# Moving the transposes of the shifts one step later in a three-bank schedule

### What does this kernel compute?

```python
xn = _layernorm(x, axis=-1)                    # x: (32, 512, 256) f32
# attention
q, k, v = per-head projections of xn           # (b, 16, 512, 16)
scores = einsum('bhqk,bhsk->bhqs', q, k) / 4   # causal: later keys are -inf
attn = softmax(scores, axis=-1)
att = einsum('hdv,bhsv->bsd', o_w, einsum('bhqs,bhsk->bhqk', attn, v))
# channel mix
x_prev = xn shifted by one token
xr = mu_r * xn + (1 - mu_r) * x_prev
xk = mu_k * xn + (1 - mu_k) * x_prev
ffn = sigmoid(xr @ W_r.T) * (square(relu(xk @ W_k.T)) @ W_v.T)
out = x + att + ffn
```

### What was edited?

Later transposes, negations and transfers.

Three tables change and no function. TensorE's `"s"` entries move from steps 0, 5, 10 and 15 to 1, 6, 11 and 16, there ahead of what those steps had. ScalarE's negations move to steps 2, 7, 12 and 17, and the transfers of `"shift"` stand right behind them (for parts 1 and 2 that is one step later than before; for 3 and 0 the step is the same). As banks are given by the order of the entries, the order (`"s"`, `"k"` 1) becomes (`"k"` 1, `"s"`) and (`"s"`, `"ot"` 2, `"ot"` 3, `"kf"` 1) becomes (`"ot"` 2, `"ot"` 3, `"s"`, `"kf"` 1), and so on, and the banks change with it.

```diff
--- before.py
+++ after.py
@@ -71,43 +71,40 @@
     lot_of = [n for n, (a, z) in enumerate(LOTS) for _ in range(a, z)]
 
     PE_WORK = {
-        0: [("s", 1, 0), ("k", 1, 1)],
-        1: [("v", 0, 1)],
+        0: [("k", 1, 1)],
+        1: [("s", 1, 0), ("v", 0, 1)],
         2: [("kf", 0, 1)],
         3: [("ot", 0, -1), ("ot", 1, -1)],
         4: [("v", 1, 1)],
-        5: [("s", 2, 0), ("ot", 2, -1), ("ot", 3, -1)],
-        6: [("kf", 1, 1)],
+        5: [("ot", 2, -1), ("ot", 3, -1)],
+        6: [("s", 2, 0), ("kf", 1, 1)],
         7: [("oc", 0, -1), ("oc", 1, -1)],
         9: [("r", 0, 1)],
-        10: [("s", 3, 0), ("op", 0, -1)],
-        11: [("r", 1, 1)],
+        10: [("op", 0, -1)],
+        11: [("s", 3, 0), ("r", 1, 1)],
         12: [("wv", 0, 1)],
         13: [("xT", 0, 2), ("xT", 1, 2)],
         14: [("wv", 1, 1)],
-        15: [("s", 0, 1)],
-        16: [("op", 1, -1)],
+        16: [("s", 0, 1), ("op", 1, -1)],
         17: [("q", 0, 2)],
         18: [("q", 1, 2)],
         19: [("k", 0, 2)],
     }
     ACT_WORK = {
         0: [("k", 0, 1)],
-        1: [("s", 1, 0), ("k", 1, 1), ("shift", 1, 0)],
-        2: [("copy", 3, -1), ("v", 0, 1)],
+        1: [("k", 1, 1)],
+        2: [("s", 1, 0), ("shift", 1, 0), ("copy", 3, -1), ("v", 0, 1)],
         3: [("kf", 0, 1)],
         5: [("v", 1, 1), ("hi_r", 0, 1)],
-        6: [("s", 2, 0), ("hi_r", 1, 1), ("shift", 2, 0)],
-        7: [("copy", 0, 0), ("kf", 1, 1)],
+        6: [("hi_r", 1, 1)],
+        7: [("s", 2, 0), ("shift", 2, 0), ("copy", 0, 0), ("kf", 1, 1)],
         8: [("oc", 0, -1), ("oc", 1, -1)],
         9: [("square", 0, 1)],
         10: [("r", 0, 1), ("square", 1, 1)],
-        11: [("s", 3, 0)],
-        12: [("shift", 3, 0), ("copy", 1, 0), ("r", 1, 1)],
+        12: [("s", 3, 0), ("shift", 3, 0), ("copy", 1, 0), ("r", 1, 1)],
         14: [("xT", 0, 2)],
         15: [("xT", 1, 2)],
-        16: [("s", 0, 1)],
-        17: [("shift", 0, 1), ("copy", 2, 0)],
+        17: [("s", 0, 1), ("shift", 0, 1), ("copy", 2, 0)],
         18: [("q", 0, 2), ("hi_k", 0, 2)],
         19: [("q", 1, 2), ("hi_k", 1, 2)],
     }
```

### What does the profiler show before the change?

One profiled execution on the slowest core, in us unless ns is written; L12 is line 12 of the kernel. 1 busy time (PEld: TensorE's weight loads), 2 busy tenths in 40 slices (PEclk: granted clock), 3 DMA queues, 4 the chain that ended last, 5 costly groups with the idle time before them and its releaser, 6 DMA issues.

```text
span 1832.9 us, 39182 instructions
## 1 busy us (share of the span) xinstructions
PE 1715.6 (94%) x13568; PEld 1122.9 (61%) x13568; DVE 1406.4 (77%) x5195; ACT 1124.8 (61%) x1608; POOL 994.1 (54%) x1518
## 2 busy tenths in 40 slices
PE   4899999999999999999999999999999999999986
PEld 3556666666666666666666666666666666666644
DVE  4778788777888777887777878877878777788761
ACT  3466666666666666666666666666666666666642
POOL 6456555556555556545556655555655555655521
PEclk9899999999999999999999999999999999999986
DMA  4322233321233331233332223332123333123300
GB/s 132 83 53 53 71 93 94 94 78 48 68 89 94 93 90 49 63 79 94 94 94 59 60 71 94 93 94 72 48 69 94 94 93 85 49 67 82 82 13 24
DMA packets 68355, 139.70 MB, mean 76 GB/s; under 512 B 7744, under 2 KB 42688, under 8 KB 68160
## 3 DMA queue, kind: packets, MB, share of 16 engines
q1 hardware_dynamic: 65856, 136.15, 28.9%
q10 hardware_dynamic: 2304, 1.05, 0.2%
HBM read 18.61 MB, written 16.78 MB: 19 GB/s over the span
## 4 chain that ended last, share of the span: by engine, by line
PE 85%; DVE 8%; ACT 4%; POOL 1%; issue 1%; DMA 0%; POOLq 0%; ACTq 0%; DVEq 0%
PE bank L585 39%; PE attn L656 16%; PE top L617 13%; PE score L634 10%; DVE top L546 5%; ACT probs L452 4%; PE bank L699 3%; PE bank L681 2%; DVE split_b L482 1%; DVE split_a L478 1%; DVE maxes L546 1%; PE bank L714 1%; POOL rows L316 0%; DMA x_in<-x 0%; POOL q_stack L380 0%
## 5 line engine op out<-in xcount | busy, mean ns | idle before, releaser
L546 DVE CUSTOM_DVE_ANT_0 top<-top,causal 128x512 f32<-128x512 f32 (+3 forms) x2048 | 949.9, 521 | 370.6 <-PE top L617 368.4
L452 ACT ACTIVATE probs<-score 128x1024 f32<-128x1024 f32 x640 | 658.0, 1028 | 432.7 <-PE attn L656 266.9
L355 POOL TENSOR_SCALAR_AFFINE_SELECT probs<-probs 128x256 f32<-128x256 f32 (+1 forms) x896 | 415.2, 478 | 783.7 <-ACT probs L452 779.5
L617 PE MATMUL top<-k_stack,q_stack 63*128 63x512 f32 (+3 forms) x2048 | 358.9, 377 | 12.7 <-DVE maxes L546 7.1
L656 PE MATMUL attn<-probs,v_ones 128*17 128x512 f32 (+3 forms) x4096 | 355.1, 442 | 1.0 <-POOL probs L355 1.0
L634 PE MATMUL score<-q_stack,k_stack 64*128 64x512 f32 (+3 forms) x2048 | 287.8, 330 | 32.0 <-ACT probs L452 31.9
L617 PEld LDWEIGHTS top<-k_stack,q_stack 63*128 63x128 f32 x2048 | 181.6, 186 | 191.5 <-issue 93.5
L546 DVE DVE_READ_ACCUMULATOR2_ANT maxes<- 128x1 f32 x2048 | 289.4, 141 | 0.0
L634 PEld LDWEIGHTS score<-q_stack,k_stack 64*128 64x128 f32 x2048 | 181.3, 188 | 56.1 <-ACT probs L452 32.4
L656 PEld LDWEIGHTS attn<-probs,v_ones 128*17 128x17 f32 x4096 | 81.5, 96 | 137.0 <-issue 77.7
L585 PE MATMUL bank<-xs,w_q 128*128 128x512 f32 x384 | 109.6, 423 | 9.1 <-POOL xs L320 9.1
(11 more groups left out here) (77 smaller groups left out, 2053.3 us busy)
## 6 DMA issues: line engine op xcount, KB each, us to landing
q_stack<-split_a SPq DMA_DIRECT2D x192, 256.0 KB, 4.5
k_stack<-split_b SPq DMA_DIRECT2D x192, 256.0 KB, 6.2
x_in<-x SPq DMA_DIRECT2D x32, 512.0 KB, 3.7
out<-total SPq DMA_DIRECT2D x32, 512.0 KB, 2.9
q_stack<-shifts ACTq DMA_DIRECT2D x128, 8.0 KB
probs<-wq_t SPq DMA_DIRECT2D x1, 256.0 KB, 4.1
probs<-wk_t SPq DMA_DIRECT2D x1, 256.0 KB, 4.3
probs<-wv_t SPq DMA_DIRECT2D x1, 256.0 KB, 4.1
```

The source lines that it names most:

```text
L355: ins = nc.gpsimd.affine_select(out=view, in_=view, compare_op=ALU.is_ge, fill=0.0, base=0, pattern=[[0, view.shape[1]], [1, P]], channel_ ...
L452: nc.scalar.activation(probs[:, j % NPB, :, :], score[:, :, :], ACT.Exp).then_inc(exp_done, 1)
L546: ins = nc.vector.tensor_tensor_reduce(out=part, in0=part, in1=causal[:, SEQ - keys:SEQ], scale=1.0, scalar=LOWEST, op0=ALU.add, op1=ALU.m ...
L617: ins = nc.tensor.matmul(top[u][:, at:at + keys], qs[rows_of, at_pair, tile * P:(tile + 1) * P], ks[rows_of, at_pair, 0:keys], start=True, ...
```

### What were the times without the change?

| | |
|---|---|
| time, median of 3 runs | 1828.01 us (1827.47 to 1836.78) |
| time of the profiled execution | 1834.64 us, span 1832.9 us |
| TensorE matmul (PE) busy | 1715.6 us, 94% of the span |
| VectorE (DVE) busy | 1406.4 us, 77% |
| ScalarE (ACT) busy | 1124.8 us, 61% |
| GpSimd (POOL) busy | 994.1 us, 54% |
| chain that ended last, by engine | PE 85%, DVE 8%, ACT 4%, POOL 1% |
| mean granted TensorE clock | 0.983 of full speed |

### Did it help?

Change in run time: +0.91%.

The changed kernel took 1848.74 us (median of 4 runs, 1844.43 to 1850.24) against 1830.49 us for the kernel before, run beside it: a ratio of 1.0091, 95% interval 1.0057 to 1.0126. It is about 18 us slower. The profiled execution after has a span of 1846.3 us and a mean granted clock of 0.987 (0.983 before), so TensorE's clock did not cause the loss. The execution profiled before took 1834.64 us, above its median, so the two spans lie 13 us apart and not 18.

The account below looks back on a forecast made before the run. The prediction took TensorE, stopped by the rotation of three banks, to bound the kernel where the change acts. It summed 1828 + 32 (loss in step 6) - 12.5 (gain in step 0) to about 1847 us, range 1829 to 1862.

Parts of the forecast that it names:

- What bounds the kernel there: Where the change acts: TensorE bounds the kernel, stopped by the rotation of three banks, not the maxima; no size given.
- The gain in step 0: Step 0: k listed first starts at about 891.54, saving 0.35 to 0.45 us a turn, 11 to 14 us.
- the price of the transposes in their new place: Step 1: transposes still have to be issued, so the saving of up to 0.59 us a turn becomes 0.35 to 0.45.
- The loss in step 6: Step 6: kf matmuls wait until VectorE reads out ot 2, costing 0.9 to 1.1 us a turn, 29 to 35 us.
- the credit for the transposes: Step 6 may start 0.1 to 0.3 us earlier without the transpose of step 5.
- That the delay is passed on: Before step 7: VectorE had waited only for TensorE (0.53 us), so the kf matmuls' delay carries on.
- The strongest way to the other side: Step 6: VectorE runs ahead in most turns, ot 2 costs only 0.2 us a turn; 13 us gain leaves 1821 us.
- The other banks and the transfers: Elsewhere: other banks look free in time, and transfers have some two steps to land; no cost counted.
- the sign: Whole kernel: slower by over 0.5%, chance 0.74; within 0.5% 0.14; faster by over 0.5% 0.12.

### Why was the prediction right?

The main cause of the measured loss is that the kf matmuls of step 6 (the second half of a channel-mix projection) now come next behind `ot` 2 on one PSUM bank, and VectorE reads `ot` 2 out in that very step, behind two maxima and two reciprocals. With the kf matmuls put ahead of the transposes, and ScalarE's list of step 7 ordered to suit, the changed kernel took 1813.29 us in place of 1848.74 us, about 35 us less, and the wait of 31.8 us in 30 turns went. The other way round, listing one transpose behind `ot` 2 and `ot` 3 in step 5 of the kernel before, with nothing moved to a later step, took 1870.42 us for 1830.18 us. The measured 18 us are the loss of 35 us less a gain of about 17 us in step 0.

- **What bounds the kernel there.** The prediction said that TensorE is stopped by the rotation of three banks, not by the maxima that the transposes need. Right: after the change TensorE's transposes show no wait at all, and the 26 us that they had waited for the q projection's bank are now waited by the k matmuls (26.1 us). The Trainium skill, page "Perfetto Trace Analysis", section "Matmuls", advises that independent matmul groups rotate through different PSUM banks, so that reading one out overlaps the next group's matmuls. The trace agrees with its purpose and shows its limit: the kernel rotates before and after, and what counts is how late that bank is read out in the list of the engine that reads it.
- **The gain in step 0.** Said: the k matmuls, listed first, start where the transposes started, and the wait for the second bank goes, worth 0.35 to 0.45 us a turn or 11 to 14 us. The mechanism was right, the size too small. With the order of step 0 alone turned round the kernel took 1813.46 us for 1830.18 us, 16.7 us less. In the changed kernel the stretch from the k matmuls of step 19 to the v matmuls of step 1 is 7.00 us (902.31 less 895.31) for 7.55 us before (894.95 less 887.40), so 0.55 us a turn. The term that was mis-sized is the price of the transposes in their new place: 0.14 to 0.24 us were taken off for them. The k matmuls of step 0 come 0.59 us sooner behind those of step 19 (4.14 for 4.73 us), as counted, and the v matmuls start 2.86 us behind them for 2.82 us before, so the transposes cost 0.04 us there.
- **The loss in step 6.** Said: 0.9 to 1.1 us a turn, 29 to 35 us. Right in the total, at the upper end: the change against its version with kf ahead is 35 us. By the turn it was too small: in the turn read, the kf matmuls start 1.34 us later in their step (2.57 for 1.23 us). Here too the credit for the transposes was too large: step 6 was to begin 0.1 to 0.3 us earlier without the ones in step 5, and began 0.06 us earlier (4.26 us behind the v matmuls of step 4, for 4.32 us), which leaves 1.28 us. The prediction counted 32 turns and the wait came in 30, which made up for a part of that.
- **That the delay is passed on.** Right: VectorE was idle before step 7 only because it waited for TensorE, and its idle time there rose from 0.53 to 1.85 us in the turn read. Over the run it waited 41.8 us more before the maxima over 384 keys. TensorE did not fill the wait with the scores of step 7 that stand behind the kf matmuls: they started at 918.04, after the kf matmuls at 916.45. The Trainium skill, page "PSUM — Partial Sum Buffer", section "Engine vs sequencer instructions", says that matmuls start and complete in program order; the trace agrees, with that wait of 1.06 us. Nor was the delay won back later in the turn: the matmuls of `r` in step 9 started 7.24 us behind the kf matmuls (923.69 less 916.45), for 7.29 us before (915.12 less 907.83).
- **The strongest way to the other side.** It was that VectorE runs ahead in most turns, so that the wait is only 0.2 us. It did not: before the maxima of step 6 VectorE sat idle for 0.52 us waiting for TensorE, in the turn read, and the wait for `ot` came in 30 turns with a mean of 1.06 us. In VectorE's list the reading out of `ot` 2 stands behind maxima whose scores TensorE makes in the same step, so it can't run ahead of that step.
- **The other banks and the transfers.** They were said to be free in time. Right: with the transposes of the other two groups alone moved the kernel took 1828.17 us for 1830.18 us, and with all of them late but kf ahead it took 1813.29 us, as little as with the order of step 0 alone (1813.46 us). After the change TensorE's waits name no transfer.

That the time came out at 1848.74 us, so close to the 1847 us predicted, is in part luck: loss (32 us counted, about 35 measured) and gain (12.5 us counted, about 17 measured) were both a few us too small, in the turn read because the transposes cost less than was counted, and these errors cancel in the sum. The mechanism and the sign were not luck.

### What carries over to other kernels?

Where buffers are handed out by the order of a list, moving one entry gives another buffer to it and to each entry that it passes, and so another predecessor to the entries that come next on these buffers: here the kf matmuls kept their bank, and `ot` 2 moved onto it ahead of them. Write out for each such entry which engine frees its buffer, in which step, and behind what. An entry whose buffer is freed within its own step, by an engine that first has to finish work which that step started, made TensorE wait here for what was left of that work (1.06 us on average in 30 turns); exchanging it with a short neighbour won back 35 us. And a good and a bad renaming can hide in one change of under one per cent, so take them apart before judging the idea that the change was made for.

### What did the runs show of the hardware that was not expected?

A transposing matmul whose record is 0.28 us long cost TensorE much less where matmuls followed at once: after the change the v matmuls began 0.03 us after it (902.28 and 902.31), and their distance from the k matmuls grew by 0.04 us (2.86 for 2.82); the transposes of `ot` began 0.11 us after it in the kernel before (905.52 and 905.63). Between two waits it stood in full: before the change 0.59 us passed from its start to that of the k matmuls behind it (891.54 and 892.13), 0.32 us of them counted as idle.
